# Product slots for two tiles, four accumulators, and two slots for the split of x1

## What was changed

The four product slots exist once for even and once for odd tiles, so ScalarE's wait on GpSimd's sums goes back two tiles instead of one. The pair of accumulators exists four times instead of twice, so VectorE's wait on GpSimd's totals goes back four tiles instead of two. x1hi and x1lo hold two chunks instead of four.

```diff
-PROD_SLOTS = NA
+PROD_TILES = 2
+ACC_SLOTS = 4
+X1_SLOTS = 2
...
-        x1hi = sb("x1hi", [P, CH, 512], F32R)
-        x1lo = sb("x1lo", [P, CH, 512], F32R)
+        x1hi = sb("x1hi", [P, X1_SLOTS, 512], F32R)
+        x1lo = sb("x1lo", [P, X1_SLOTS, 512], F32R)
...
-        prods = sb("prods", [P, PROD_SLOTS, JB * H])
-        acc = sb("acc", [P, 2, 2, H])
+        prods = sb("prods", [P, PROD_TILES, NA, JB * H])
+        acc = sb("acc", [P, ACC_SLOTS, 2, H])
...
-                    left = prods[:, 0, :] if e == 0 else psum4[:, :]
-                    pool.tensor_tensor(psum4[:, :], left, prods[:, e + 1, :], ALU.add).then_inc(prods_added, 1)
+                    left = prods[:, u % PROD_TILES, 0, :] if e == 0 else psum4[:, :]
+                    pool.tensor_tensor(psum4[:, :], left, prods[:, u % PROD_TILES, e + 1, :], ALU.add).then_inc(prods_added, 1)
...
-                wait(act, ya_ready, (q - CH + 1) * (DC * NA))
+                wait(act, ya_ready, (q - X1_SLOTS + 1) * (DC * NA))
...
-                wait(act, prods_added, i * (D * (NA - 1)) + ((u - 1) * (NA - 1) + max(e, 1)))
+                wait(act, prods_added, i * (D * (NA - 1)) + ((u - PROD_TILES) * (NA - 1) + max(e, 1)))
...
-                    wait(dve, folded, i * (2 * D) + 2 * (u - 1))
+                    wait(dve, folded, i * (2 * D) + 2 * (u - ACC_SLOTS + 1))
...
-                    a = acc[:, u % 2, m % 2, :]
+                    a = acc[:, u % ACC_SLOTS, m % 2, :]
```

More of the change, by code:

```diff
@@ L448, in finish_tile @@
                 wait(pool, macs, i * (D * MACS) + (u + 1) * MACS)
-                pool.tensor_tensor(total[:, :], psum2[:, :], acc[:, u % 2, :, :].rearrange("p m h -> p (m h)"),
+                pool.tensor_tensor(total[:, :], psum2[:, :], acc[:, u % ACC_SLOTS, :, :].rearrange("p m h -> p (m h)"),
                                    ALU.add).then_inc(folded, 1)
@@ L544, in layer1_bank @@
                 ready = yd_ready if step in DVE_STEPS else ya_ready
-                hi = x1hi[:, c, dd * P:(dd + 1) * P]
-                lo = x1lo[:, c, dd * P:(dd + 1) * P]
+                hi = x1hi[:, c % X1_SLOTS, dd * P:(dd + 1) * P]
+                lo = x1lo[:, c % X1_SLOTS, dd * P:(dd + 1) * P]
                 pe.matmul(bank[:, 0:n], lhsT=hi, rhs=w1hi[:, cols], start=True, stop=False)
@@ L715, in x1_copy @@
                 wait(act, l0_mm, (q + 1) * T0)
-                wait(act, ya_ready, (q - CH + 1) * (DC * NA))
-                act.activation(x1hi[:, c % CH, :], l0[:, :], ACT.Identity, bias=b0c[:, :]).then_inc(x1_out, 1)
+                wait(act, ya_ready, (q - X1_SLOTS + 1) * (DC * NA))
+                act.activation(x1hi[:, c % X1_SLOTS, :], l0[:, :], ACT.Identity, bias=b0c[:, :]).then_inc(x1_out, 1)
             def layer1_bank(i, c, s):
@@ L728, in layer1_bank @@
                 wait(act, ya_ready, i * (D * NA) + (g + 1))
-                wait(act, prods_added, i * (D * (NA - 1)) + ((u - 1) * (NA - 1) + max(e, 1)))
+                wait(act, prods_added, i * (D * (NA - 1)) + ((u - PROD_TILES) * (NA - 1) + max(e, 1)))
                 for j in range(fields(k)):
-                    ins = act.activation(prods[:, e, j * H:(j + 1) * H], y[m % Y_BANKS][:, j * H:(j + 1) * H],
+                    ins = act.activation(prods[:, u % PROD_TILES, e, j * H:(j + 1) * H], y[m % Y_BANKS][:, j * H:(j + 1) * H],
                                          ACT.Copy, scale=e_sc[:, u, k * JB + j:k * JB + j + 1])
@@ L862, in x1_remainder @@
                 wait(dve, x1_out, q + 1)
-                dve.scalar_tensor_tensor(x1lo[:, c % CH, :], l0[:, :], b0c[:, :], x1hi[:, c % CH, :].bitcast(F32),
+                dve.scalar_tensor_tensor(x1lo[:, c % X1_SLOTS, :], l0[:, :], b0c[:, :], x1hi[:, c % X1_SLOTS, :].bitcast(F32),
                                          ALU.add, ALU.subtract).then_inc(x1_split, 1)
```

## The program it belongs to

```python
def _cin_layer(X0, Xi, W, b):
    H = W.shape[0]
    F0_, Fi = (X0.shape[1], Xi.shape[1])
    Wr = W.reshape(H, F0_, Fi)
    return jnp.einsum('hjk,bjd,bkd->bhd', Wr, X0, Xi) + b[None, :, None]

e = jnp.stack([tbl_0[ids[:, 0]], ..., tbl_38[ids[:, 38]]], axis=1)   # 1024 x 39 x 16
Xi = e
for W, b in Ws:                                                     # three layers, H = 128
    Xi = _cin_layer(e, Xi, W, b)
    res.append(Xi.sum(axis=2))
z = jnp.concatenate(res, axis=1)
h = jnp.concatenate([z, dense_ctx], axis=1)
h = jnp.maximum(h @ W_top1 + b_top1, 0.0)
h = jnp.maximum(h @ W_top2 + b_top2, 0.0)
y = h @ W_top3
```

## The kernel as it stood

| | before |
|---|---|
| time, median of 3 | 1477.14 us |
| the profiled execution | 1477.02 us |
| its span | 1475.2 us |
| TensorE matmul busy (PE) | 1316.8 us, 89% |
| VectorE busy (DVE) | 1193.4 us, 81% |
| ScalarE busy (ACT) | 836.5 us, 57% |
| GpSimd busy (POOL) | 1087.6 us, 74% |
| chain that ended last, by engine | PE 38%, POOL 29%, issue 17%, DVE 8%, ACT 4% |
| pair products on VectorE, L817 | 224, mean 1003 ns |
| granted TensorE clock, mean | 0.963 |

### One profiled run, no edit

The page is one execution under the profiler, slowest core; times in us unless marked ns, Lnnn a source line. Parts: engine busy times, 40 slices in busy tenths (PEclk is TensorE's granted clock), DMA queues, the critical chain, the costliest instruction groups (busy, mean ns, idle before and its releaser), DMA issues.

```text
span 1475.2 us, 27638 instructions
## 1 busy us (share of the span) xinstructions
PE 1316.8 (89%) x6029; PEld 1045.1 (71%) x6029; DVE 1193.4 (81%) x3507; ACT 836.5 (57%) x2618; POOL 1087.6 (74%) x1090
## 2 busy tenths in 40 slices
PE   2169889998999999899989899999999999999987
PEld 2146666777877788777877678777887778778865
DVE  2169889997889988899798788999889897999860
ACT  2235565665556665566556565566656656667552
POOL 7628878887588867888588785888678884666560
PEclk9579999999999999999999999999999999999999
DMA  9132222420223212322224112232224122232001
GB/s 246 40 88 56 57 61 59 114 48 19 58 64 111 58 41 59 93 50 58 61 61 112 37 31 57 66 108 57 46 56 113 33 56 57 69 99 56 10 14 29
DMA packets 109562, 96.23 MB, mean 65 GB/s; under 512 B 41976, under 2 KB 80384, under 8 KB 109104
## 3 DMA queue, kind: packets, MB, share of 16 engines
q1 hardware_dynamic: 99376, 91.48, 24.1%
q0 software_dynamic: 9984, 2.58, 1.7%
HBM read 73.69 MB, written 20.32 MB: 64 GB/s over the span
## 4 chain that ended last, share of the span: by engine, by line
PE 38%; POOL 29%; issue 17%; DVE 8%; ACT 4%; DMA 2%; POOLq 1%; DVEq 0%; SPq 0%; ACTq 0%
POOL e_land L420 13%; POOL psum L440 10%; PE y L547 8%; PE y L549 8%; PE y L548 8%; DVE acc L902 5%; PE tail L573 4%; POOL psum L445 3%; POOL total L449 3%; ACT prods L732 2%; DVE tr L817 2%; PE l L525 2%; PE l L526 1%; PE l L527 1%; ACT e_tr L671 1%
## 5 line engine op out<-in xcount | busy, mean ns | idle before, releaser
L902 DVE SCALAR_TENSOR_TENSOR acc<-y,e_sc,acc 128x128 f32<-128x128 f32 x2688 | 743.1, 339 | 68.1 <-PE y L549 66.3
L732 ACT ACTIVATE prods<-y,e_sc 128x128 f32<-128x128 f32 x2048 | 580.5, 376 | 338.9 <-PE y L549 212.8
L547 PE MATMUL y<-w1hi,x1hi 128*128 128x512 f32 (+1 forms) x1280 | 553.2, 432 | 80.9 <-DVE acc L902 35.1
L548 PE MATMUL y<-w1lo,x1hi 128*128 128x512 f32 (+1 forms) x1280 | 502.8, 393 | 0.0
L549 PE MATMUL y<-w1hi,x1lo 128*128 128x512 f32 (+1 forms) x1280 | 502.4, 393 | 0.0
L440 POOL TENSOR_TENSOR psum<-psum,prods 128x512 f32<-128x512 f32 x256 | 342.4, 1337 | 130.6 <-ACT prods L732 113.5
L420 POOL DMA_INDIRECT e_land<-in_tbl,ids_sb x312 | 315.0, 1010 | 96.7 <-issue 76.3
L547 PEld LDWEIGHTS y<-w1hi,x1hi 128*128 128x128 f32 x1280 | 245.7, 192 | 178.9 <-DVE acc L902 59.0
L549 PEld LDWEIGHTS y<-w1hi,x1lo 128*128 128x128 f32 x1280 | 244.8, 191 | 50.7
L548 PEld LDWEIGHTS y<-w1lo,x1hi 128*128 128x128 f32 x1280 | 246.8, 193 | 45.3 <-issue 0.2
L817 DVE TENSOR_TENSOR tr<-x0a,x0s 117x512 f32<-117x512 f32 (+1 forms) x224 | 224.6, 1003 | 51.7 <-DMA x0s<-x_scratch 27.7
(11 more groups left out here) (73 smaller groups left out, 830.4 us busy)
## 6 DMA issues: line engine op xcount, KB each, us to landing
x0s<-x_scratch SPq DMA_DIRECT2D x96, 312.0 KB
x0s<-x_scratch SPq DMA_DIRECT2D x64, 234.0 KB
x_scratch<-x2t SPq DMA_DIRECT2D x128, 64.0 KB, 1.7
x2g<-x_scratch SPq DMA_DIRECT2D x16, 512.0 KB, 3.8
xg_scratch<-e_tr SPq DMA_DIRECT2D x8, 936.0 KB, 5.6
e_land<-in_tbl,ids_sb POOLq DMA_INDIRECT x312
x0s<-x_scratch SPq DMA_DIRECT2D x32, 156.0 KB
gram<-in_L_rec_W SPq DMA_DIRECT2D x1, 2496.0 KB, 11.2
```

Of the source, the lines that this page charges most:

```text
L547: pe.matmul(bank[:, 0:n], lhsT=hi, rhs=w1hi[:, cols], start=True, stop=False)
L548: pe.matmul(bank[:, 0:n], lhsT=hi, rhs=w1lo[:, cols], start=False, stop=False)
L732: ins = act.activation(prods[:, e, j * H:(j + 1) * H], y[m % Y_BANKS][:, j * H:(j + 1) * H], ACT.Copy, scale=e_sc[:, u, k * JB + j:k * JB ...
L902: ins = dve.scalar_tensor_tensor(a, y1, x, a, ALU.mult, ALU.add)
```

## Expected

It took a ring of buffers released late by GpSimd to bound the steady part. From a 108.7 us ceiling it expected about a third of a microsecond in 112 tiles: 1477 - 37 = 1440 us, range 1415 to 1466.

## Timing with the edit

The edit saved 3.2% of the run time.

The changed kernel takes 1431.59 us (median), beside 1477.49 us for the kernel before in the same comparison: a ratio of 0.9675, with a 95% interval of 0.9654 to 0.9697. One of the four executions of the changed kernel took 1503.62 us at a granted clock of 0.833, where the other three had 0.963 to 0.965; the ratio is taken from the fast executions alone and is not the quotient of the two medians. The profiled execution spans 1429.4 us instead of 1475.2 us, 45.8 us less, at the same mean clock (0.965 and 0.963).

A forecast was written before the change was run, and what follows sets the result against it.

The forecast's parts named there:

- The ring of buffers: Steady tiles: GpSimd's late buffer release holds ScalarE (123.6 us) and VectorE (45.4 us); both waits should nearly go.
- it adds no work: Whole kernel: the change was said to add no instruction.
- Halving x1's slots costs nothing: x1 copy: free, because the slot to be written was last read a whole chunk earlier.
- The ceiling: TensorE's weight loads for a new bank: waits of 59.0 us for VectorE plus 49.7 for ScalarE, 108.7 us at most.
- about a third of a microsecond: Expected gain in each of 112 steady tiles, 37 us in all.
- GpSimd's round of 10.06 us: Sums of one tile to the next with three gathers; leaves little under a 10.57 us tile in 13 of 16.
- The forecast's other sentence: Steady tiles: GpSimd's mean is about 9.3 us, and the deeper buffers let it lag and catch up.
- VectorE's remaining waits: TensorE's waits: not all 108.7 us comes back, since VectorE's own pair products hold banks as well.
- The way to the other side: VectorE's pair products: 170 of 224 slowed to 1.70 us, 119 us more, ending near 1490 us; slower 0.05.

## Review

### Why the prediction was right, and where a step was off

**Main cause.** The kernel gained 46 us (1477.49 to 1431.59) because GpSimd may now fall further behind while it issues gathers, so that it no longer holds TensorE in those tiles, and makes that up in the three tiles of an iteration that have none. Its lag, counted from VectorE's first instruction on a tile to the end of that tile on GpSimd, grew to 27.7 us in tile 7, where it had been at most 21.9 in any tile. TensorE took 76.5 us for tiles 0 to 7 in place of 82.2, and GpSimd 19.9 us for the three tiles without gathers in place of 27.1. That it is this backlog is shown by leaving out all gathers but those of the first 128 rows: then the kernel before took 1423.72 us and the changed one 1425.04, no gain from depth, and TensorE took 76.5 us for tiles 0 to 7 in both.

**The ring of buffers, and that it adds no work: right.** The forecast was that GpSimd's late release of products and accumulators holds ScalarE and VectorE, and through them TensorE. ScalarE's wait for GpSimd fell from 123.6 to 19.5 us, VectorE's from 45.4 us to none in the list, and TensorE's share of the chain that ended last rose from 38% to 65%. ScalarE waited 66 times for GpSimd's sums before, in 128 tiles, 1.9 us a time, and 14 times after; TensorE's weight loads waited for ScalarE 55 times before, 0.9 us a time, and 18 times after. The Trainium skill ("Perfetto Trace Analysis", section "Optimization Strategy") says that the same gap repeated on an engine that should be full can mean too little SBUF or PSUM for the next tile, as in the count of buffers; the trace agrees for TensorE's 55 gaps.

**Halving x1's slots costs nothing: right.** Alone it gave a ratio of 0.9994 (0.9980 to 1.0008).

**The ceiling as a sum of two waits: its size was near, its reading as two prices did not hold.** The forecast added TensorE's waits for VectorE (59.0 us) and ScalarE (49.7 us) to a ceiling of 108.7 us and took a third of it. Of that 43.4 us came back. But the two parts have no prices of their own, and the sum is not time of the kernel either. With the product slots for two tiles alone the kernel took 1475.84 us beside 1479.04, though the sum fell by 20.0 us, to 88.7; with the four accumulator pairs alone it took 1483.18 beside 1479.04; only both gave the 46 us. GpSimd works in one order: fold tile u-2, hand it on, sum tile u-1. With two accumulator pairs VectorE's start of tile u hangs on that fold, and with one set of products ScalarE's first product of tile u hangs on the sum that follows at once. Loosening one leaves the other where it was, and part of the wait goes over: with the products alone TensorE's wait for VectorE rose from 59.0 to 82.4 us; with the accumulators alone its wait for ScalarE rose from 49.7 to 72.7 us. GpSimd's lag in tile 7 was 20.7 us before, 20.9 with the products alone, 22.3 with the accumulators alone and 27.7 with both.

**The size: too small by 9 us, and spread evenly where it was not even.** The forecast had "about a third of a microsecond" in each of 112 steady tiles, 37 us; it was a share of the ceiling and not worked out from the tiles. The spans differ by 45.8 us. On TensorE the gain is 6.9 us an iteration, 0.43 us a tile as a mean, but some 0.7 us in each of tiles 0 to 7, 0.4 in tiles 8 to 10 and nothing in tiles 11 to 15. The forecast also held that in the 13 tiles with gathers GpSimd's round of 10.06 us leaves little under the 10.57 us of a tile. That step failed for the first eight: TensorE took 9.6 us a tile there, less than GpSimd's round, while the lag grew. The forecast's other sentence, that the deeper buffers let GpSimd lag and catch up, was the right one. What there was to win could be read from GpSimd's idle time in the tiles without gathers: in tile 10 of the fourth iteration it stood idle for products 6.54 us before, near the 6.9 to 7.0 us that an iteration gained; after, it had work there. A tile without gathers was put 3.9 us below 10.06 on GpSimd; when it has work waiting it takes 6.3 to 6.7 us in that iteration, 3.4 to 3.8 us less.

**VectorE's remaining waits: there, their reason not shown.** That VectorE's own pair products hold banks was given as a reason why not all comes back. TensorE still waits 49.2 us for VectorE, and 47.6 us in the kernel before with only the first 128 rows gathered. No run shows that the pair products are what keeps VectorE then.

**The way to the other side: did not come.** It was that GpSimd's sums meet VectorE's pair products more often, which then take longer. They met about as often: of 224 pair products 131 began while one of GpSimd's adds ran before, and 127 after. But such a one took 1.22 us as a mean before and 1.03 after. The mean of all fell from 1003 to 888 ns, and VectorE was busy 25.9 us less with them. That is no second cause of the gain: with the four accumulator pairs alone they fell to 931 ns, and the kernel gained nothing (1483.18 us beside 1479.04).

What is left is small on GpSimd's side: the changed kernel with all gathers is at 0.9675 of before, and with only those of the first 128 rows at 0.9631. In the steady part the two can't be told apart, 164.3 us an iteration on TensorE with all gathers and 164.2 without; their spans differ by 6.3 us, and on TensorE the first iteration takes 160.9 us with all gathers and 154.8 without.

### What to carry to other kernels

Where an engine has a burst of other work in some tiles, ask how far it may fall behind and whether the quiet tiles can use the backlog: look for its idle time in the quiet tiles, which here was near what the deeper buffers gave back (6.54 us and 7.0 us). In this kernel all buffers that the slow engine releases had to be deepened together, since loosening one link moved the wait to the next release in its order; a test of one alone that shows nothing doesn't show that depth is useless. A mean per tile hides this; the spacing of one instruction per tile, laid out over an iteration, shows it. Lay it out for two engines: on the slow one it shows where it catches up, on the one that it held where the time is won.

### What the runs showed of the hardware

Pair products read two operands from SBUF and took 677 ns at their shortest and 1824 at their longest in the kernel before. Of its 224, 62 met none of GpSimd's adds and took 677 to 706 ns. 131 began while one of these adds ran, and 124 of them ended 0.5 to 0.7 us after that add had ended. One began at 666.30 us in the kernel before, took 1.70 us, and ended 0.56 us after the second of two sums (668.00 against 667.44). VectorE's subtraction on the same shapes (pairs_lo), which reads one operand from SBUF and one from PSUM, took 669 to 692 ns in all 224 cases, though 128 of them began while one of GpSimd's adds ran. The Trainium skill ("SBUF — State Buffer", section "SBUF: two separate sides") says that VectorE, with two SBUF inputs, and GpSimd, when it reads SBUF, take turns on a shared pair of ports for whole instructions; the trace agrees in both rows, the one that waits and the one that doesn't. No run here took the sharing away by itself.

Unexpected was how much the mean moves with timing alone: 1003 ns in the kernel before, 1004 with the product slots for two tiles alone, 931 with the four accumulator pairs alone, 1000 with two slots for x1 alone, 888 in the changed kernel, and with only the first 128 rows gathered 904 in the kernel before and 944 in the changed one, for the same instructions on the same data shapes. GpSimd's sums moved the other way with the change, from 1337 to 1368 ns.

One gather came late in the fifth iteration, in the same tile in both traces (tile 5). GpSimd's timeline of the kernel after:

```profile
809.46 0.96 POOL L422 DMA_INDIRECT e_land<-in_tbl,ids_sb  x1
817.58 1.48 POOL L422 DMA_INDIRECT e_land<-in_tbl,ids_sb  x1 [7.15 <-issue]
```

GpSimd had nothing that the profile shows to wait for. The tile took 17.2 us after and 16.5 before, where the same tile of the second to seventh iterations otherwise took 9.8 to 10.3, and the iteration took 169.9 us after and 175.4 before, where the one ahead of it took 162.9 and 170.4. The deeper buffers didn't hide it: the iteration with it is some 5 to 7 us longer in both kernels. Its cause stays open.
